# Residual copy one row earlier, pair loads moved to the odd row, in the first layer of a two-layer attention kernel

**Profiler page.** The page is one execution under the profiler, slowest core; times in us unless marked ns, Lnnn a source line. Parts: engine busy times, 40 slices in busy tenths (PEclk is TensorE's granted clock), DMA queues, the critical chain, the costliest instruction groups (busy, mean ns, idle before and its releaser), DMA issues.

```text
span 4598.6 us, 139623 instructions
## 1 busy us (share of the span) xinstructions
PE 4219.2 (92%) x39172; PEld 3146.2 (68%) x39172; DVE 3911.1 (85%) x12527; ACT 3611.7 (79%) x11400; POOL 2478.3 (54%) x2207
## 2 busy tenths in 40 slices
PE   4547999999999999999999979999999999999999
PEld 0005666666666666666666668888888888888887
DVE  7777888888888888888888868888888888888888
ACT  3436888888888888888888868888888888888887
POOL 3006777777777777777777733333333333333333
PEclk8778999999999999999999989999999999999999
DMA  8885666666666666666666634444444444444343
GB/s 332 330 314 162 208 209 207 210 206 208 203 212 204 210 209 209 208 207 208 207 209 206 200 93 106 107 105 106 106 106 105 106 107 104 106 106 108 103 106 93
DMA packets 780178, 787.33 MB, mean 171 GB/s; under 512 B 108272, under 2 KB 607344, under 8 KB 780144
## 3 DMA queue, kind: packets, MB, share of 16 engines
q1 hardware_dynamic: 780144, 786.93, 55.4%
HBM read 443.75 MB, written 208.67 MB: 142 GB/s over the span
## 4 chain that ended last, share of the span: by engine, by line
PE 46%; issue 17%; POOL 13%; DVE 13%; DMA 4%; SPq 2%; ACT 2%; DVEq 1%; POOLq 1%; ACTq 0%
PE ps L759 11%; PE ps L661 10%; PE ps L677 5%; PE ps L621 5%; PE ps L807 4%; DVE ps L1049 4%; PE ps L795 4%; DVE qk_sb L1109 3%; POOL og_sb L476 3%; POOL sum L468 3%; POOL xln L442 3%; PE ps L736 3%; POOL xln L440 3%; POOL sum L470 3%; DVE prod L1067 2%
## 5 line engine op out<-in xcount | busy, mean ns | idle before, releaser
L1049 DVE CUSTOM_DVE_ANT_0 ps<-ps,nbias 128x256 f32<-128x256 f32 x4096 | 1638.7, 447 | 369.6 <-PE ps L621 219.5
L847 ACT ACTIVATE p_sb<-ps,nmax 128x256 f32<-128x256 f32 x2048 | 960.4, 480 | 244.4 <-DVE nmax L1049 236.2
L858 ACT ACTIVATE p_sb<-ps,nmax 128x256 f32<-128x256 f32 x2048 | 946.3, 471 | 184.8 <-DVE nmax L1049 184.7
L1067 DVE STREAM_TRANSPOSE prod<-p_sb 128x256 f32<-128x256 f32 x1024 | 601.7, 627 | 18.0 <-ACT p_sb L858 0.6
L661 PE MATMUL ps<-ident_sb,p_sb 128*128 128x128 f32 x4096 | 615.0, 273 | 0.0
L1049 DVE DVE_READ_ACCUMULATOR2_ANT nmax<- 128x1 f32 x4096 | 578.3, 141 | 0.0
L1109 DVE SCALAR_TENSOR_TENSOR qk_sb<-ps,qk_sb 128x512 f16<-128x512 f32 x768 | 530.3, 690 | 15.1 <-ACT qk_sb L890 9.8
L610 PE MATMUL ps<-qk_sb 64*128 64x256 f16 x6144 | 425.9, 271 | 96.1 <-ACT p_sb L858 94.8
L526 POOL TENSOR_TENSOR ya<-ya,mean_r 128x512 f32<-128x512 f32 x128 | 164.1, 1282 | 646.5 <-DMA ya<-x_dram 640.8
L651 PE MATMUL ps<-pT_sb,v_sb 128*64 128x256 f32 x4096 | 498.5, 385 | 1.9 <-DVE x L1143 1.1
L661 PEld LDWEIGHTS ps<-ident_sb,p_sb 128*128 128x128 f32 x4096 | 479.8, 141 | 12.3 <-ACT p_sb L847 0.4
(11 more groups left out here) (144 smaller groups left out, 9469.3 us busy)
## 6 DMA issues: line engine op xcount, KB each, us to landing
turned_dram<-prod SPq DMA_DIRECT2D x512, 256.0 KB, 2.8
pT_sb<-turned_dram SPq DMA_DIRECT2D x512, 256.0 KB, 3.2
stacked<-qk_sb SPq DMA_DIRECT2D x2048, 64.0 KB, 2.0
prod<-sums_dram SPq DMA_DIRECT2D x512, 128.0 KB, 3.0
x_in<-in_x_dram SPq DMA_DIRECT2D x128, 256.0 KB, 3.0
w_in<-in_ln_w_dram SPq DMA_DIRECT2D x128, 256.0 KB, 3.6
b_in<-in_ln_b_dram SPq DMA_DIRECT2D x128, 256.0 KB, 4.1
x_dram<-x SPq DMA_DIRECT2D x128, 256.0 KB, 2.3
```

Of the source, the lines that this page charges most:

```text
L847: nc.scalar.activation(p_sb[:, h % 4, t, :], psS[h % 2][:, t, :], ACT.Exp, bias=nmax[:, par, 2 * h + t:2 * h + t + 1], scale=-1.0, accum_o ...
L858: nc.scalar.activation(p_sb[:, h, t, :], psS0[h][:, t, :], ACT.Exp, bias=nmax[:, par, 2 * h + t:2 * h + t + 1], scale=-1.0, accum_out=rsum ...
L1049: last = v.tensor_tensor_reduce(bank[:, t, :], bank[:, t, :], nbias[:, h, t, :], 1.0, BIG, ALU.add, ALU.min, nmax[:, par, 2 * h + t:2 * h ...
L1067: last = v.transpose(blocks[:, h, :, t, :].rearrange("p (i u) j -> p i u j", u=JT), p_sb[:, h, t, :].rearrange("p (u j i) -> p i u j", u=J ...
```

**Old kernel.**

| quantity | value |
|---|---|
| median of 3 runs | 4611.23 us (4610.62 to 4616.47) |
| the profiled execution | 4600.57 us, span 4598.6 us |
| first layer's rows, window 1000 to 2000 us | 56 pairs: 17.86 us a pair |
| busy in that window | PE 935.03, DVE 870.39, ACT 816.05, POOL 757.79 us |
| granted TensorE clock in that window | 1.00 |
| DMA in that window | 0.64 of the engines' time, 208 GB/s |

**Task.**

```python
# layer 0: 128 channels, 256 rows of 256 columns, 4 heads of 64; statistics by _gn and over everything
x_n = (gn(x) - mu) * rsqrt(var + EPS) * ln_w + ln_b
q, k, v = proj(wq), proj(wk), proj(wv)
g = sigmoid(proj(wg_w) + wg_b)
bias = einsum('hc,bcij->bhij', wb, x_n)
a = softmax(q.k * scale + bias)            # along a row, 256 x 256 for each head and row
o = g * einsum('bhijk,bhcik->bhcij', a, v)
x = x + einsum('oc,bcij->boij', wrep_w, o) + wrep_b
# layer 1: x = x + attention(gn(x)), 8 heads of 32
```

**Modification.** The residual of pair p is copied at the end of its own pass over GpSimd's work, behind `sum_pair`, where before it was copied behind the first `normalise_outputs` of the next pass. The multiplication by w moves from `center_pair`, at the end of a pass, into `split_pair`, behind the pass's first `normalise_outputs`. On SP the three loads of a pair go out one row earlier, in the odd row; they stand behind the two block loads and before the store of the inverse sums, as before. SP's loop over rows has two blocks of four rows written out at its end, where it had one.

```diff
-def each_row(eng, rows, blk, row):
+def each_row(eng, rows, blk, row, tail=1):
...
-    with eng.Fori(1, n - 1) as b:
+    with eng.Fori(1, n - tail) as b:
...
-    for k in range(blk):
-        row(n - 1, k, True, True, k < blk - 1)
+    for b in range(n - tail, n):
+        for k in range(blk):
+            row(b, k, True, True, b < n - 1 or k < blk - 1)
...
                     load_turned(r, 1, k % 2, b * 2 + k // 2)
-                if cur and k % 2 == 0 and not (isinstance(b, int) and b * 2 + k // 2 + 2 >= NP):
-                    load_pair(b * 2 + k // 2 + 2, k // 2)
+                if nxt and k % 2 == 1 and not (isinstance(b, int) and b * 2 + k // 2 + 3 >= NP):
+                    load_pair(b * 2 + k // 2 + 3, (k // 2 + 1) % 2)
                 if cur:
                     store_sums(r, k % 2)
...
                 nc.gpsimd.tensor_tensor(xln[:, par], xln[:, par], rstd, ALU.mult).then_inc(S0["nstep"], 1)
+
+            def split_pair(i, par):
+                p = i * 2 + par
                 pool.wait_ge(S0["nstep"], p * 5 + 2)
                 nc.gpsimd.tensor_tensor(xln[:, par], xln[:, par], w_in[:, par], ALU.mult).then_inc(S0["nstep"], 1)
-
-            def split_pair(i, par):
-                p = i * 2 + par
                 pool.wait_ge(S0["nstep"], p * 5 + 3)
...
-            def pair0(i, par, out, rest, split, sums, center):
+            def pair0(i, par, out, first, sums, center):
                 p = i * 2 + par
                 if out:
                     normalise_outputs(p * 2 - 4)
-                if rest:
-                    residual_pair(i - 1 + par, 1 - par)
-                if split:
+                if first:
                     split_pair(i, par)
...
                 if sums:
                     sum_pair(i - 2 + (par + 1) // 2, (par + 1) % 2)
+                if first:
+                    residual_pair(i, par)
                 if center:
                     center_pair(i + par, 1 - par)
```

More of the change, by code:

```diff
@@ L369, in _ @@
             load_pair(1, 1)
-            each_row(sp, H, 4, row0)
+            each_row(sp, H, 4, row0, tail=2)
             store_pair(NP - 1, 1)
@@ L503, in _ @@
             center_pair(0, 0)
[L504 to L507, removed]
+            pair0(0, 0, False, True, False, True)
+            pair0(0, 1, False, True, False, True)
+            pair0(1, 0, True, True, False, True)
+            pair0(1, 1, True, True, True, True)
             with pool.Fori(2, NP // 2 - 1) as i:
                 for par in range(2):
[L510 to L514, removed]
+                    pair0(i, par, True, True, True, True)
+            pair0(NP // 2 - 1, 0, True, True, True, True)
+            pair0(NP // 2 - 1, 1, True, True, True, False)
+            pair0(NP // 2, 0, True, False, True, False)
+            pair0(NP // 2, 1, True, False, True, False)
             square_pair(NP // 2 - 1, 1)
```

**Predicted.** The prediction saw no engine full, a ceiling of 125 us from TensorE's waiting, and SP's in-order queue running almost as long a cycle; it counted 0.2 us a pair, 4611 - 26 = 4585 us, range 4535 to 4632 us.

**Outcome.** Change in run time: +0.48%.

The changed kernel is slower: 4627.4 us (4619.12 to 4636.81, 17 runs) against 4606.4 us (4589.38 to 4619.77, 17 runs), a ratio of 1.0048 with a 95% interval of 1.0039 to 1.0058. The two profiled spans, 4620.3 and 4598.6 us, differ by 21.7 us, about as much as the medians.

A forecast was written before the change was run, and what follows sets the result against it.

The forecast's parts named there:

- the strongest to the other side: Row with loads and pair store: late read-back and block loads stall TensorE 0.2 us a pair longer, 4637 us; slower 0.25.
- GpSimd's wait for the loads goes: Before a pair's first normalisation: GpSimd's wait for the pair's last load, 2.25 us a pair, is removed whole.
- the stall changes rows: Inverse sums' read-back: 1.2 us and the loads' issue time move to the odd row; first normalisation earlier, second later.
- GpSimd's wait as a limit: TensorE's output projection waits 0.98 us a pair for the normalisation, GpSimd being late; ceiling of the gain 125 us.
- about half of SP's 0.47 us a pair, 0.2 us: SP's in-order queue: half its 0.47 us a pair of waiting for VectorE's blocks is gained, 26 us over 128 pairs.
- the move of the delay as an even trade: Sums' store to read-back, 3.80 us with loads, 2.57 us without: the 1.2 us moves from even to odd row.

**Why the prediction was wrong.**

The prediction was 4585 us, faster with a chance of 0.55. The kernel took 4627.4 us for 4606.4 us, 0.48% more. The number lies inside the stated range of 4535 to 4632 us, but on the side that had a chance of 0.25. The way that the prediction named as the strongest to the other side came nearest, in kind and in size: with loads and pair store in one row TensorE would stall 0.2 us a pair longer, 4637 us. Its stall grew by 0.3 us a pair, and the pair by 0.17 us.

**Main cause.** In the row that has the pair's loads, the store of the inverse sums stands behind 768 KB of loads in one queue. Its read-back is late, the normalisation waits for it, and the output projection waits for the normalisation. The loads stand ahead of that store in both kernels, but in the odd row the chain is longer. This path, from VectorE's inverse sums to the normalisation, took 7.66 us with the loads in the even row and 8.15 us with them in the odd row, and TensorE's idle time before the output projection grew from 0.39 to 0.70 us a pair. The number that shows that this path sets the time of both: with the loads of w and b cut to 64 of 512 columns that idle time is 0.00 in both kernels, they take 4528.9 us (changed) and 4527.9 us (before), and of the 21 us between them nothing is left that the runs show. What makes the path longer in the odd row is shown only in part, as said below.

**Right: GpSimd's wait for the loads goes.** 126.2 us in 1000 before, no such wait after.

**Right: the stall changes rows.** The late read-back moved from the pair's first normalisation to its second.

**Wrong as a ceiling: GpSimd's wait as a limit.** The prediction took TensorE's 0.98 us a pair of waiting for GpSimd as what could be gained at most, and GpSimd's wait for the loads as a cause of it. The sum counts time twice: of TensorE's 21.3 us of idle time before the output projection, 21.2 us lie inside the 33.3 us in which its weight loads waited. The idle time alone is 0.38 us a pair, or 49 us over 128 pairs. And the wait for the loads hid a wait for the read-back: in the pair at 1528 us of the kernel before, the read-back landed 0.17 us after GpSimd was free. Over the pairs, from the read-back's issue to the normalisation took 3.86 us before and 3.79 us where GpSimd's work alone was changed, so GpSimd's lateness cost that step about 0.07 us. With GpSimd's part of the change alone (residual copied earlier, multiplication by w later, loads as before) the wait for the loads fell from 126.2 to 73.9 us, the one for the read-back rose from 34.4 to 94.0 us, and the time was the same (ratio 1.0000, 0.9991 to 1.0010).

**The step that failed: "about half of SP's 0.47 us a pair, 0.2 us".** The prediction counted half of the time that SP's in-order queue waited for VectorE's blocks as a gain, without a reason for the half. SP's wait for VectorE's blocks did fall, from 26.2 to 6.8 us in 1000, and its wait for the inverse sums from 13.8 to nothing in the list. But no pair got shorter by it: a pair took 17.97 us after 17.80 us. These waits were the slack of a queue that was nearly the limit; after the change the queue was later against VectorE (0.45 us from the inverse sums' end to their store, 0.18 before) and the slack was used up. Its wait for the sums' landing rose at the same time from 131.5 to 171.3 us. Split by rows, from SP's timeline, that wait stayed the same in the row with the loads (106.3 and 106.7 us) and rose in the other, from 25.2 to 64.6 us, where the store of the finished pair no longer stands between the sums' store and the read-back; with that store moved into the row without loads the changed kernel's wait there was 32.0 us.

**Mis-sized: the move of the delay as an even trade.** The prediction let the delay change rows at about the same size. The path from the inverse sums to the normalisation grew by 0.49 us: 0.27 us because SP reaches the store later, 0.29 us because the landing takes longer (3.91 for 3.62 us from the store to the read-back), less 0.07 us on the read-back. The store of the finished pair in the same row is probably part of it: with that store moved to the other row the changed kernel took 1.0028 times the kernel before and not 1.0048 times, and put beside the loads in the kernel before it cost 0.12% (0.02 to 0.22). The rest of the pair's time, the engines' part, got 0.32 us shorter with the loads in the odd row, so 0.17 us a pair is left, 0.17 x 128 = 22 us, the measured difference.

**Open.** Where the engines' part gets shorter is seen in TensorE's idle time, not why. While its stall before the output projection grew, its wait for ScalarE's probabilities fell; from 1000 to 2000 us, first before and then after:

```profile
PE ps L610 <- ACT p_sb L858: 43.0, 112, 0.6
```

```profile
PE ps L611 <- ACT p_sb L859: 28.1, 87, 0.6
```

That is 0.26 us a pair less, against 0.30 us more before the projection. By rows, from TensorE's timeline: behind the late normalisation in the odd row the wait for the probabilities is 0.09 us (0.29 us in that row before), while behind the late one in the even row it had stayed at 0.47 us (0.42 us in that row after). So most of the longer stall in the odd row took the place of another wait. No run changed this alone. Nor was it tried why SP reaches the sums' store later in the odd row even with the pair store apart (0.44 us), which is most of what the path is longer by there. Two variants would have told more and were not run: the loads in the odd row with GpSimd's old order, and the loads through another queue than the sums' store, which would tell the order in one queue from the mere number of bytes under way.

**What to carry to other kernels.**

When an engine waits for transfer A and is then only just late for transfer B, look at when B lands before counting A's wait as a gain. In an in-order queue, a bulk prefetch with plenty of time is paid by the small dependent transfers behind it (store, landing, read-back): its place is to be judged by what stands behind it. Here the move by one row lost 21 us, the small store put ahead of the loads lost more (1.0109 times the kernel before), and fewer bytes gained 77 to 78 us in either kernel. SP's queue waited for engines 4% of its time: that was close to being the limit, and the change that spent this slack showed no gain. When waits are added up, leave out the time that two of them share.

**What the runs showed of the hardware.**

A store of 16 KB, from its issue to the read-back that waits for its landing, took 2.00 us on average in the row without loads of the changed kernel with few bytes. Behind 320 KB of loads it took 2.18 us in the kernel before and at most 2.28 us in the changed kernel, where 43 of 59 read-backs waited for the landing; behind 768 KB it took 3.62 and 3.91 us in the same two. The Trainium skill, "DMA: Bandwidth & Descriptors", section "Queues, rings and completion order", says that each DMA engine consumes a queue's descriptors in ring order; the growth from 2.18 to 3.62 us and from 2.28 to 3.91 us, by the bytes of the loads alone, agrees with that, but no run here put the loads on another queue.

Being behind the loads costs a larger store as well: the 256 KB of a finished pair took 2.3 us to land in the row without loads and 3.8 us beside them (medians), as the list of issues from 1000 to 2000 us shows, first before and then after:

```profile
x_dram<-x SPq DMA_DIRECT2D x56, 256.0 KB, 2.3
```

```profile
x_dram<-x SPq DMA_DIRECT2D x56, 256.0 KB, 3.8
```

The DMA engines were busy 0.64 of their time on average in both kernels, so that mean does not tell the two apart; the times of single transfers in one row do.
